# A fused attention and mixture-of-experts layer: four engines' loops written out, and the router logits as plain fp32 products

## The chip, the cores and the metric

The kernel runs on one core of a Trainium2 chip. The metric is the device time of one execution, in microseconds. Three runs of the kernel before gave 713.79, 714.98 and 717.17 us; the median is 714.98 us.

## The reference, cut to what matters

The input is x, 16 batches of 256 rows of 256 features, in fp32. A small vector per batch gives shifts, scales and gates (sa, ca, ga for the attention, sb, cb, gb for the feed-forward part).

```
h = layernorm(x) * (1 + ca) + sa
x = x + ga * attention(h)          # 16 heads, 4 key heads, local block and pooled keys
h = layernorm(x) * (1 + cb) + sb
probs  = softmax(h @ w_router)     # 256 features, 128 experts: the router logits
top 4 of probs -> weights of 8 basis functions, per row
basis  = silu(h @ w_gate) * (h @ w_up)       # 8 blocks of 128
out    = (basis mixed by the weights) @ w_down + shared expert
x = x + gb * out
```

## The kernel before, in words

Rows are taken in 32 tiles of 128. Each batch has two tiles; most of the attention work belongs to the second tile of a batch (the first one's attention result is worked out once in the opening, for all batches). Matrix products run in fp32r. To keep fp32 accuracy each operand is split into a high part (the value cast to fp32r) and a low part (the rest), and a product is three products: `mm3` (L648 to L653) issues high x high (L651), high x low (L652) and low x high (L653).

Each engine has its own instruction stream, written out by hand as a list of steps: `opening()`, then `body(2, ...)`, then a loop over `body(b, ...)` for b from 3 to 14, then `closing()`. The loops stand at L641 (GpSimdE), L1261 (TensorE), L1712 (ScalarE) and L2485 (VectorE). In a loop the body is issued once, with b in a register, so wait values and some addresses are worked out by register instructions. `body(2, ...)` is the same list of steps as straight code with constants, but `real(m0 - 2)` is false there, so VectorE's `f_add` for tile m0 - 2 is left out of it. SyncE, which issues every DMA, has a loop of its own at L426 over b from 2 to 15: per batch it loads the gate rows and value rows and stores two finished tiles.

A body works on three things at once: the attention of batch b (scores, exps, transposed probabilities, values, output projection), the projections of batch b + 1, and the feed-forward part of the tiles m0 = 2b - 3, m1 = 2b - 2 and m2 = 2b - 1. Engines are tied by semaphores alone. In the order of TensorE's body: eight score products (`scores`, a mask product at L881 and an `mm3`; from the fourth on each waits until the exps of three steps before are done), with chunks of the feed-forward part (`f_chunk`, 512 columns) between; the transposed features of tile m1 (`f_features`, L934); the logits of m1 (`f_logits`) and a chunk; the projections of batch b + 1 (`project`); values; transposed probabilities (L897); the features of m2; the logits of m2; the pooled transposes (L914) and the pooled product (L920, which waits for VectorE's `pooled`, L2089); the output projection; and last the transposed coefficients of m2 (`f_coefT`, L972). Then the next body begins with its first score product.

On VectorE a body begins with `normed` (L1810, L1811), `f_coefficients`, `add_first` (L2094), `f_add` of tile m0 - 2 (L2186, L2188), two chunks, `add_attention` (L2099, L2101) and the first maximum (`maxima`, L2046), whose result ScalarE's exps (L1417) need. Later come `rotate_k` and `rotate_q` (L1732 to L1734), `split_probs`, `split_k`, `f_norm`, `f_split`, `split_q`, `split_out`, `f_top4` (L2126 to L2132), `split_v` and `pooled`.

For the router: ScalarE's `f_hidden` writes the features hf2 in fp32 (L1442, semaphore f_hf) and casts them to the high part fh (L1446, semaphore f_hi); VectorE's `f_split` makes the low part fl (L2122, semaphore f_lo). `f_logits` waits for f_lo and issues two `mm3`, so six products of 128 columns into PSUM. VectorE's `f_top4` reads them. The router weights come in the piece "rd" of the weight loads: SyncE loads it into a staging buffer, ScalarE casts the high parts (L1348), GpSimdE subtracts for the low parts (L463).

Of the kernel before, what the change touches and what calls it, by code (L numbers as in the profile page):

```python
# [8 lines left out]
F32R = mybir.dt.float32r  # L9
# [3 lines left out]
P = 128  # L13
B, T, D = 16, 256, 256
# [6 lines left out]
NE, NB = 128, 8  # L21
# [23 lines left out]
A0, A1, A2, A3, AO, FM, FR = 0, 1, 2, 3, 4, 5, 6  # L45


def build(nc, x_in, wq_sem, wk_sem, wq_geo, wk_geo, wv, wo, logit_scale, w_router, w_gate, w_up,
# [18 lines left out]
    with ExitStack() as ctx:  # L67
        def sb(name, shape, dt=F32):
            return ctx.enter_context(nc.sbuf_tensor(name, shape, dt))
# [4 lines left out]
        ps = ctx.enter_context(nc.psum_tensor("ps", [P, 8, 512], F32))  # L74
# [12 lines left out]
        wo_l = sb("wo_l", [P, 8, D], F32R)  # L87
        wgu_h = sb("wgu_h", [P, 2, NCH, 512], F32R)
        wgu_l = sb("wgu_l", [P, 2, NCH, 512], F32R)
        wr_h = sb("wr_h", [P, 2, NE], F32R)  # L90
        wr_l = sb("wr_l", [P, 2, NE], F32R)
        wd_h = sb("wd_h", [P, 3, D], F32R)
        wd_l = sb("wd_l", [P, 3, D], F32R)
        mix = sb("mix", [P, NB])
# [50 lines left out]
        hf2 = stage[1][:, 768:1024].rearrange("p (h n) -> p h n", h=2)  # L145
# [92 lines left out]
        S = {n: sem(n) for n in names}  # L238
# [4 lines left out]
        def d_rows(ap):  # L243
            return ap.rearrange("(h p) n -> p h n", p=P)
# [21 lines left out]
        def split_views(name, stg):  # L266

            s3 = halves(stg)
            if name == "kv":
                return [(s3, wqkv_h[:, :, QC:QKV], wqkv_l[:, :, QC:QKV])]  # L270
            if name in ("qs", "qg"):
                e0 = 0 if name == "qs" else 32
                r = []
                for h in range(2):
                    for t in range(2):
                        src = s3[:, h, 256 * t:256 * t + 256].rearrange("p (s j e) -> p j s e", s=2, j=4)
                        dst = [w[:, h, 512 * t:512 * t + 512].rearrange("p (j s e) -> p j s e", j=4, s=2)
                               [:, :, :, e0:e0 + 32] for w in (wqkv_h, wqkv_l)]
                        r.append((src, dst[0], dst[1]))
                return r  # L280
            if name in ("o0", "o1"):
                t = int(name[1])
                return [(stg[:].rearrange("p (j n) -> p j n", j=4), wo_h[:, 4 * t:4 * t + 4, :],
                         wo_l[:, 4 * t:4 * t + 4, :])]
            if name == "rd":
                return [(stg[:, 0:256].rearrange("p (h n) -> p h n", h=2), wr_h[:], wr_l[:]),
                        (stg[:, 256:1024].rearrange("p (k n) -> p k n", k=3), wd_h[:], wd_l[:])]
            if name == "sh":
                s4_ = stg[:].rearrange("p (a h n) -> p a h n", a=2, h=2)
                return [(s4_[:, a], wgu_h[:, :, 0, 256 * a:256 * a + 256], wgu_l[:, :, 0, 256 * a:256 * a + 256])  # L290
                        for a in range(2)]
            a, c0 = (0 if name[0] == "g" else 256), 1 + 2 * int(name[1])
            return [(s3.rearrange("p h (c n) -> p h c n", c=2), wgu_h[:, :, c0:c0 + 2, a:a + 256],
                     wgu_l[:, :, c0:c0 + 2, a:a + 256])]
# [15 lines left out]
        def _(sp):  # L310
# [11 lines left out]
            def load_piece(i):  # L322
                name, stg, s = PIECES[i], stage[i % 2], S[f"stage_ld{i % 2}"]
                s3 = halves(stg)
                if i >= 2:
                    before = PIECES[i - 2]
                    if before[0] == "m":
                        sp.wait_ge(S["mod_ps"], 1)
                    else:
                        sp.wait_ge(S["piece_lo"], SPLIT.index(before) + 1)  # L330
                if name[0] == "m":
                    sp.dma_start(s3, d_rows(wmod)[:, :, 0:512]).then_inc(s, 16)
                elif name == "kv":
                    sp.dma_start(s3[:, :, 0:128], d_rows(wk_sem)).then_inc(s, 16)
                    sp.dma_start(s3[:, :, 128:256], d_rows(wk_geo)).then_inc(s, 16)
                    sp.dma_start(s3[:, :, 256:512], d_rows(wv)).then_inc(s, 16)
                elif name in ("qs", "qg"):
                    sp.dma_start(s3, d_rows(wq_sem if name == "qs" else wq_geo)).then_inc(s, 16)
                elif name in ("o0", "o1"):
                    o4 = stg[:].rearrange("p (j n) -> p j n", j=4)  # L340
                    for k in range(2):
                        sp.dma_start(o4[64 * k:64 * k + 64], wo_rows[k, int(name[1])]).then_inc(s, 16)
                elif name == "rd":
                    sp.dma_start(stg[:, 0:256].rearrange("p (h n) -> p h n", h=2), d_rows(w_router)).then_inc(s, 16)
                    sp.dma_start(stg[:, 256:512], w_down).then_inc(s, 16)
                    sp.dma_start(stg[:, 512:1024].rearrange("p (h n) -> p h n", h=2), d_rows(sw_down)).then_inc(s, 16)
                elif name == "sh":
                    s4_ = stg[:].rearrange("p (a h n) -> p a h n", a=2, h=2)
                    sp.dma_start(s4_[:, 0], d_rows(sw_gate)).then_inc(s, 16)
                    sp.dma_start(s4_[:, 1], d_rows(sw_up)).then_inc(s, 16)  # L350
                else:
                    w, n = (w_gate if name[0] == "g" else w_up), int(name[1])
                    sp.dma_start(s3, d_rows(w)[:, :, 512 * n:512 * n + 512]).then_inc(s, 16)
# [85 lines left out]
        def _(gp):  # L439
# [198 lines left out]

            opening()
            body(2, True, True)  # L640
            with gp.Fori(3, B - 1) as b:  # L641
                body(b, True, True)
            closing()

# [2 lines left out]
        def _(pe):  # L647
            def mm3(out_, lh, ll, rh, rl, start, stop, **kw):  # L648


                pe.matmul(out_, lh, rh, start=start, stop=False, **kw)  # L651
                pe.matmul(out_, lh, rl, start=False, stop=False, **kw)  # L652
                return pe.matmul(out_, ll, rh, start=False, stop=stop, **kw)  # L653
# [294 lines left out]
                ins.then_inc(S["m_ps"], 1)  # L948

            def f_logits(n, u):  # L950
                pe.wait_ge(S["f_lo"], n + 1)
                if real(n - 2):
                    pe.wait_ge(S["mT_lo_r"], n - 1)
                for h in range(2):
                    ins = mm3(ps[:, FM, 256:384], fh[u][:, h, :], fl[u][:, h, :], wr_h[:, h, :], wr_l[:, h, :],
                              h == 0, h == 1)
                ins.then_inc(S["l_ps"], 1)

            def f_down(n):
# [298 lines left out]

            opening()
            body(2, True, True)  # L1260
            with pe.Fori(3, B - 1) as b:  # L1261
                body(b, True, True)
            closing()

# [2 lines left out]
        def _(act):  # L1267
# [441 lines left out]

            opening()  # L1710
            body(2, True, True)
            with act.Fori(3, B - 1) as b:  # L1712
                body(b, True, True)
            closing()

# [2 lines left out]
        def _(ve):  # L1718
# [763 lines left out]
            opening()  # L2482

            body(2, True, True)
            with ve.Fori(3, B - 1) as b:  # L2485
                body(b, True, True)
            closing()

# [60 lines left out]
```

## Time and profile before

| | |
|---|---|
| median of three runs | 714.98 us |
| profiled execution | 709.71 us |
| its span in the trace | 707.9 us |
| TensorE busy | 671.8 us, 4033 products |
| VectorE busy | 557.9 us |
| ScalarE busy | 384.2 us |
| GpSimdE busy | 268.1 us |

The span is what the trace covers; the execution's own time is 1.8 us longer. All rows come from that one execution. Times in rows are microseconds from the span's start, a duration behind a start is in microseconds as well, and "ns" is written where it is meant. A row `[0.17 <-issue]` says that the engine stood idle for 0.17 us before it, and what ended the wait. A product and the load of its weights are two instructions; they stand as PE and PEld, and overlap. Ends of products are modelled, so paces are read from starts.

### The profile page before, as it was taken

Reading aid. Unit: us, or ns where it says so; the run is one execution under the profiler, and the core shown is the slowest. Engines: PE = TensorE matmul, PEld = TensorE weight load, DVE = VectorE, ACT = ScalarE, POOL = GpSimd, SP = SyncE. Lnnn points to the kernel's source line nnn. Section 1 sums busy time; section 2 is a strip of 40 time slices with the busy share of each in tenths; the row PEclk is TensorE's granted clock in tenths of the full one; section 3 lists DMA queues with packets and bytes.
Section 4 is the critical chain, followed back from the end, with each engine's and each line's share of the span. In section 5 each row is a group of like instructions: output and inputs, shape, how many; then the busy total and the mean of one; then the engine's idle time right before and its main releaser. Section 6 shows DMA issues by size and latency. Waiting matters only on the chain.

```text
span 707.9 us, 14208 instructions
## 1 busy us (share of the span) xinstructions
PE 671.8 (95%) x4033; PEld 570.5 (81%) x4033; DVE 557.9 (79%) x1795; ACT 384.2 (54%) x1278; POOL 268.1 (38%) x395
## 2 busy tenths in 40 slices
PE   7999988999999999999999999999999999999986
PEld 5987976888888888887888888888888888887764
DVE  5467255888888888888888888888888888898775
ACT  2776345565655556464637465645556464646331
POOL 5743551334242434252423334242434252433322
PEclk7578597999999999999999999999999999999999
DMA  8631220000101010100000010101010100000000
GB/s 262 207 92 45 75 56 30 1 28 1 37 9 35 7 35 7 35 7 21 21 15 28 0 35 7 35 7 35 7 35 7 35 7 17 26 16 28 17 7 31
DMA packets 24985, 24.95 MB, mean 35 GB/s; under 512 B 2928, under 2 KB 22656, under 8 KB 24960
## 3 DMA queue, kind: packets, MB, share of 16 engines
q1 hardware_dynamic: 24960, 24.65, 11.8%
q8 instruction: 12, 0.20, 0.1%
q14 instruction: 13, 0.11, 0.1%
HBM read 19.84 MB, written 4.80 MB: 35 GB/s over the span
## 4 chain that ended last, share of the span: by engine, by line
PE 55%; DVE 23%; issue 8%; ACT 6%; POOL 2%; SPq 2%; DMA 2%; DVEq 1%; POOLq 0%; ACTq 0%
PE ps L651 15%; PE ps L652 14%; PE ps L653 14%; PE ps L897 3%; DVE prod L2172 3%; DVE both L2159 3%; DVE qT_l L2040 2%; PE ps L881 2%; DVE take L2129 2%; PE ps L767 1%; PE ps L701 1%; ACT kT_h L1404 1%; DVE pT_l L2076 1%; DVE oT_l L2081 1%; POOL rs L535 1%
## 5 line engine op out<-in xcount | busy, mean ns | idle before, releaser
L651 PE MATMUL ps<-wgu_h,fh 128*128 128x512 f32 x320 | 134.5, 420 | 0.0
L652 PE MATMUL ps<-wgu_l,fh 128*128 128x512 f32 x320 | 126.8, 396 | 0.0
L653 PE MATMUL ps<-wgu_h,fl 128*128 128x512 f32 x320 | 126.8, 396 | 0.0
L1417 ACT ACTIVATE probs<-ps,nmax 128x130 f32<-128x130 f32 x256 | 91.4, 373 | 50.2 <-DVE nmax L2046 50.1
L1458 ACT ACTIVATE both<-ps 128x256 f32<-128x256 f32 x160 | 58.5, 383 | 51.4 <-PE ps L653 51.3
L2172 DVE SCALAR_TENSOR_TENSOR prod<-both,w,ps 128x128 f32<-128x128 f32 x256 | 77.6, 345 | 9.7
L546 POOL TENSOR_TENSOR both<-both,prod 128x256 f32<-128x256 f32 x64 | 47.2, 738 | 96.2 <-DVE prod L2172 95.2
L519 POOL TENSOR_TENSOR pp<-probs,rinv 128x24 f32<-128x24 f32 x64 | 14.4, 246 | 154.9 <-DVE rinv L2052 154.9
L653 PEld LDWEIGHTS ps<-wgu_h,fl 128*128 128x128 f32 x320 | 60.4, 189 | 14.6
L2159 DVE SCALAR_TENSOR_TENSOR both<-both,ps 128x256 f32<-128x256 f32 x160 | 66.2, 414 | 6.5 <-ACT both L1458 6.5
L651 PEld LDWEIGHTS ps<-wgu_h,fh 128*128 128x128 f32 x320 | 60.8, 190 | 8.4 <-DVE prod L2172 0.3
L652 PEld LDWEIGHTS ps<-wgu_l,fh 128*128 128x128 f32 x320 | 60.8, 190 | 7.9
L522 POOL TENSOR_TENSOR probs<-probs,rinv 128x1024 f32<-128x1024 f32 x32 | 60.9, 1904 | 0.0
L2046 DVE TENSOR_REDUCE nmax<-ps 128x2 f32<-128x260 f32 x128 | 50.8, 416 | 11.9 <-PE ps L653 11.8
L1417 ACT ACTIVATION_READ_ACCUMULATOR probs<-ps,nmax 128x1 f32 x256 | 53.5, 209 | 0.0
L1423 ACT CAST pT_h<-ps 128x512 fp32r<-128x512 f32 x64 | 37.6, 587 | 21.2 <-PE ps L897 20.4
L651 PE MATMUL ps<-kT_h,qT_h 128*128 128x260 f32 x128 | 48.6, 380 | 0.0
L2076 DVE TENSOR_TENSOR pT_l<-ps,pT_h 128x512 fp32r<-128x512 f32 x64 | 43.2, 675 | 3.6 <-ACT pT_h L1423 3.4
L651 PE MATMUL ps<-wqkv_h,hh 128*128 128x256 f32 (+1 forms) x128 | 45.4, 354 | 0.0
L652 PE MATMUL ps<-wqkv_l,hh 128*128 128x256 f32 (+1 forms) x128 | 43.9, 343 | 0.0
L653 PE MATMUL ps<-wqkv_h,hl 128*128 128x256 f32 (+1 forms) x128 | 43.6, 340 | 0.0
L881 PE MATMUL ps<-mask,id 128*128 128x260 bf16 x128 | 37.2, 291 | 5.9 <-ACT probs L1417 4.2
(332 smaller groups left out, 1923.4 us busy)
## 6 DMA issues: line engine op xcount, KB each, us to landing
x<-in_L_attn_x_dram SPq DMA_DIRECT2D x8, 512.0 KB, 7.4
out_dram<-x SPq DMA_DIRECT2D x32, 128.0 KB, 1.8
gate_a<-gates SPq DMA_DIRECT2D x16, 128.0 KB, 3.7
gate_f<-gates SPq DMA_DIRECT2D x16, 128.0 KB, 3.1
upd<-vw SPq DMA_DIRECT2D x16, 96.0 KB
both<-in_L_attn_Wo_dram SPq DMA_DIRECT2D x4, 256.0 KB, 3.8
both<-in_L_ffn_w_gate_dram SPq DMA_DIRECT2D x2, 512.0 KB, 3.8
both<-in_L_ffn_w_up_dram SPq DMA_DIRECT2D x2, 512.0 KB, 3.9
```

Of the source, the lines that this page charges most:

```text
L522: gp.tensor_tensor(probs[:, 8 * t:8 * t + 8, 0:P], probs[:, 8 * t:8 * t + 8, 0:P], scale.to_broadcast([P, 8, P]), ALU.mult).then_inc(S["p_ ...
L546: gp.tensor_tensor(acc, acc, prod[:, k - 1, :], ALU.add).then_inc(S["mix_sum"], 1)
L651: pe.matmul(out_, lh, rh, start=start, stop=False, **kw)
L652: pe.matmul(out_, lh, rl, start=False, stop=False, **kw)
L653: return pe.matmul(out_, ll, rh, start=False, stop=stop, **kw)
L881: pe.matmul(o, id16[:], mask16[:], start=True, stop=False)
L1417: ins = act.activation(probs[:, h, :], ps[:, A0 + g % 3, NK * s:NK * s + NK], ACT.Exp, bias=nmax[:, h:h + 1], accum_out=psums[:, h:h + 1])
L1458: act.activation(th[(k + u) % 2], ps[:, FR + (k + u) % 2, 0:256], ACT.Tanh, scale=0.5).then_inc(S["th_ready"], 1)
L2046: ve.tensor_reduce(nmax[:, 2 * g:2 * g + 2], ps[:, A0 + g % 3, 0:2 * NK].rearrange("p (s k) -> p s k", k=NK), X, ALU.max, negate=True).the ...
L2076: ve.tensor_tensor(pT_l[:, s, :], ps[:, A3, :], pT_h[:, s, :].bitcast(F32), ALU.subtract).then_inc(S["pT_lo"], 1)
L2159: ve.scalar_tensor_tensor(act_g[r], th[r], 1.0, bank[:, 0:256], ALU.add, ALU.mult).then_inc(S["ag_ready"], 1)
L2172: ins = ve.scalar_tensor_tensor(prod[:, k - 1, P * i:P * i + P], act_g[r][:, P * i:P * i + P], w8[u][:, 2 * (k - 1) + i:2 * (k - 1) + i + ...
```

## The change

The loops over bodies 3 to 14 on GpSimdE, TensorE, ScalarE and VectorE become Python loops, so that each of the twelve bodies is issued as straight code with constants. SyncE's loop stays. The router weights are loaded into an fp32 buffer wr of their own, and are no longer split. `f_logits` waits for f_hf in place of f_lo, and issues two fp32 products of hf2 and wr in place of six fp32r products.

```diff
-        wr_h = sb("wr_h", [P, 2, NE], F32R)
-        wr_l = sb("wr_l", [P, 2, NE], F32R)
+        wr = sb("wr", [P, 2, NE])
...
             if name == "rd":
-                return [(stg[:, 0:256].rearrange("p (h n) -> p h n", h=2), wr_h[:], wr_l[:]),
-                        (stg[:, 256:1024].rearrange("p (k n) -> p k n", k=3), wd_h[:], wd_l[:])]
+                return [(stg[:, 256:1024].rearrange("p (k n) -> p k n", k=3), wd_h[:], wd_l[:])]
...
                 elif name == "rd":
-                    sp.dma_start(stg[:, 0:256].rearrange("p (h n) -> p h n", h=2), d_rows(w_router)).then_inc(s, 16)
+                    sp.dma_start(wr[:], d_rows(w_router)).then_inc(s, 16)
...
             body(2, True, True)
-            with gp.Fori(3, B - 1) as b:
+            for b in range(3, B - 1):
                 body(b, True, True)
...
             def f_logits(n, u):
-                pe.wait_ge(S["f_lo"], n + 1)
+                pe.wait_ge(S["f_hf"], n + 1)
                 if real(n - 2):
                     pe.wait_ge(S["mT_lo_r"], n - 1)
                 for h in range(2):
-                    ins = mm3(ps[:, FM, 256:384], fh[u][:, h, :], fl[u][:, h, :], wr_h[:, h, :], wr_l[:, h, :],
-                              h == 0, h == 1)
+                    ins = pe.matmul(ps[:, FM, 256:384], hf2[:, h, :], wr[:, h, :], start=h == 0, stop=h == 1)
                 ins.then_inc(S["l_ps"], 1)
...
-            with pe.Fori(3, B - 1) as b:
+            for b in range(3, B - 1):
...
-            with act.Fori(3, B - 1) as b:
+            for b in range(3, B - 1):
...
-            with ve.Fori(3, B - 1) as b:
+            for b in range(3, B - 1):
```

## Rows read from the trace of the kernel before

**Rows 1.** The page, busy time and share of the span:

```profile
PE 671.8 (95%) x4033; PEld 570.5 (81%) x4033; DVE 557.9 (79%) x1795; ACT 384.2 (54%) x1278; POOL 268.1 (38%) x395
```

**Rows 2.** Stretches: length, then busy time (instructions) by engine, granted clock, DMA:

```profile
141.18:178.51 37.33, 36.63 (x231) 31.56 (x229) 31.93 (x101) 21.38 (x74) 13.76 (x21) 1.00 0.04 14
...
330.83:368.80 37.97, 37.01 (x229) 31.55 (x230) 32.27 (x104) 21.42 (x75) 13.76 (x21) 1.00 0.07 20
...
634.57:707.90 73.33, 63.01 (x356) 50.65 (x353) 55.39 (x180) 29.21 (x96) 24.01 (x38) 1.00 0.08 23
```

**Rows 3.** Waits of the weight loader, 216.84 to 634.57: total us, times, longest:

```profile
PEld ps L881 <- ACT probs L1417: 7.7, 11, 0.7
PEld ps L881 <- issue: 7.1, 22, 0.4
PEld ps L934 <- DVE both L2117: 7.0, 11, 0.7
PEld ps L920 <- issue: 4.1, 11, 0.4
```

**Rows 4.** Timeline of TensorE at the edge from body 6 to body 7:

```profile
330.39 0.27 PE L972 MATMUL ps<-tab,exco 128*128 128x128 f32 x1
330.83 0.28 PE L881 MATMUL ps<-mask,id 128*128 128x260 bf16 x1 [0.17 <-issue]
...
334.30 0.28 PE L881 MATMUL ps<-mask,id 128*128 128x260 bf16 x1 [0.23 <-ACT probs L1417]
```

**Rows 5.** Timeline of TensorE at the start of body 2, straight code:

```profile
141.07 0.27 PE L972 MATMUL ps<-tab,exco 128*128 128x128 f32 x1
141.17 0.27 PE L881 MATMUL ps<-mask,id 128*128 128x260 bf16 x1
...
144.22 0.28 PE L881 MATMUL ps<-mask,id 128*128 128x260 bf16 x1
```

**Rows 6.** Timeline of VectorE, first maximum in body 2 and body 7:

```profile
142.86 0.42 DVE L2046 TENSOR_REDUCE nmax<-ps 128x2 f32<-128x260 f32 x1
...
329.07 0.43 DVE L2186 TENSOR_TENSOR updf<-ps,gate_f 128x256 f32<-128x256 f32 x1
...
332.98 0.42 DVE L2046 TENSOR_REDUCE nmax<-ps 128x2 f32<-128x260 f32 x1
```

**Rows 7.** Timeline of VectorE and TensorE late in body 7:

```profile
364.96 0.29 DVE L2089 TENSOR_TENSOR ppT<-ps,ppT 32x128 fp32r<-32x128 f32 x1
...
365.35 0.36 PE L920 MATMUL ps<-vw_r,ppT 96*128 96x256 f32 x1 [0.20 <-issue]
```

**Rows 8.** DMA queues: packets, MB, share; body 2, then 216.84 to 634.57 (all of its rows):

```profile
q8 instruction: 1, 0.02, 0.2%
...
q1 hardware_dynamic: 9181, 8.36, 6.6%
```

**Rows 9.** Timeline of TensorE, the logits in body 7 and the chunk behind:

```profile
343.38 0.31 PE L651 MATMUL ps<-wr_h,fh 128*128 128x128 f32 x1
...
344.08 0.45 PE L651 MATMUL ps<-wgu_h,fh 128*128 128x512 f32 x1
```

**Rows 10.** Timeline of TensorE, fp32 products of 68 columns, and that stretch's clock:

```profile
33.57 1.06 PE L701 MATMUL ps<-tab,upd 128*128 128x68 f32 x4
34.43 1.06 PE L701 MATMUL ps<-tab,shared 128*128 128x68 f32 x4
...
30.00:34.00 4.00, 4.00 (x19) 3.91 (x20) 1.76 (x6) 4.00 (x11) 0.49 (x1) 0.50 0.44 109
```

**Rows 11.** Timeline of TensorE, output projection, products of 256 columns:

```profile
366.13 0.28 PE L653 MATMUL ps<-wo_h,oT_l 128*128 128x256 f32 x1
...
367.20 0.28 PE L653 MATMUL ps<-wo_h,oT_l 128*128 128x256 f32 x1
```

**Rows 12.** Timeline of TensorE in the opening, first logits:

```profile
115.39 0.47 PE L651 MATMUL ps<-wr_h,fh 128*128 128x128 f32 x1 [1.86 <-DVE fl L2122]
```

**Rows 13.** Timeline of GpSimdE in the opening, low part of the router weights:

```profile
49.01 0.72 POOL L463 TENSOR_TENSOR wr_l<-both,wr_h 128x256 fp32r<-128x256 f32 x1 [3.42 <-ACT wd_h L1348]
```

## The prediction

> **What bounds the kernel now.** I read the page's busy shares first. TensorE is busy for 95% of the span [rows 1], so what matters is which engine makes it wait, and where. The table of stretches, cut at the first scores product of each body, is next [rows 2]: body 2, which is already straight code, takes 37.33 us; body 7, in the middle of the loop, takes 37.97 us. The twelve looped bodies run from 178.51 to 634.57, so 456.06 us, 38.0 each. The clock column says 1.00 in both, so the clock does not explain the 0.64 us. The last part, 73.33 us, is straight code already.
>
> The list of who waited for whom, over eleven looped bodies, shows four places where the weight loader stands idle [rows 3]: the score products for "issue" (two of these per body), the score products for ScalarE's exps, the feature transposes L934 for VectorE, and the pooled product L920. The idle times there are 0.65, 0.70, 0.64 and 0.37 us per body; they overlap other work, so I price them by start times below.
>
> The start times of TensorE at the body's edge are in [rows 4]. From the last transpose of a body (L972, 330.39) to the next body's mask product (330.83) 0.44 us pass; at a straight edge it is 0.10 us: in [rows 5] the same product starts at 141.17, right behind L972 at 141.07. A back edge costs 0.34 us. From 330.83 to the fourth score product at 334.30 it is 3.47 us, against 3.05 us in the straight body (141.17 to 144.22). That stall of 0.42 us is VectorE's lateness: its first maximum starts 2.15 us behind the body's first product in the loop (332.98) and 1.69 us behind it in body 2 (142.86) [rows 6], and scores(b,3) waits for the exps that follow it.
>
> **The change part by part. (1) Straight code on four queues.** It removes the branch (0.34 us on TensorE's path at each of 11 back edges, 3.7 us) and the register arithmetic for each wait value and dynamic address. On VectorE that arithmetic sits in small gaps: in the rows between the pooled split and the first maximum I see ppT at 364.96 and, one body period of 38.0 us after 332.98, the next maximum at 370.98, so 6.02 us. Step by step against body 2's timeline, five gaps are shorter there: the denominator to add_first by 0.22 us, the two halves of f_add and of add_attention by 0.12 us each, the chunks' steps by 0.1 us, add_first to f_add by 0.1 us: about 0.6 us. Against that, body 2 has one step less: the update of tile m0-2, two operations of 0.43 us of which the first stands at 329.07 [rows 6], 0.9 us. So body 2 alone does not prove that the stall goes. I therefore measure from the last common point. L920 waits for the pooled split (364.96 plus its 0.29 us, L920 at 365.35) [rows 7]. From L920, TensorE needs 3.45 us to the edge at 368.80 in the loop, 3.11 us without the branch, and 3.05 us more to the fourth scores: 6.16 us. VectorE needs 6.02 - 0.6 = 5.42 us to the first maximum, then 1.32 us to the exps' release (332.98 to 334.30), less the 0.39 us by which L920 starts later: 6.35 us. So 0.2 us of the 0.42 us stall stays and 0.22 us goes, in 12 bodies 2.6 us. Straight code is worth 3.7 + 2.6 = 6.3 us.
>
> The rest of the body does not gain: the waits at L934 and L920 [rows 3] hang on chains that run through ScalarE, GpSimdE and long VectorE steps, in whose shadow the arithmetic lies, so I let them stay as they are. On the other queues, GpSimdE and ScalarE lose their arithmetic too; both have slack, and I put them at nothing. SyncE keeps its loop, and all its DMAs keep their places.
>
> Straight code must be fetched. In the stretch from 216.84 to 634.57 the list of DMA queues has data packets only; body 2 has its instruction packet of 16 KB on TensorE's queue [rows 8], and ran faster, so I price the fetch at 0. Its cover is the 37 us that a body lasts.
>
> The Trainium skill ("Runtime: NRT & Kernel Launch", Instruction fetch mechanics) says that a taken branch to a target outside the two-page window stalls for a fetch. With such a stall on each edge the sum would rise by more; the trace disagrees, since no instruction packet moves in the loop. Its "Advanced Engine Details and Errata" (Control Flow Timing) gives 108 ns for a compare-and-branch; by that the edges would be worth 1.2 us in all instead of 3.7 us.
>
> **(2) Router products.** Before, one tile's logits are six products of 128 columns. They start at 343.38 and the chunk behind them at 344.08 [rows 9]: 0.70 us, of which the first takes a little more, so 0.112 us each and 0.67 us. After, there are two fp32 products. The trace has real fp32 products, and each shows as two pairs of weight load and product (L978, L701). So four pairs replace six. What does a 128-column fp32 pair cost? No row has it. Lower end: the weight load's pace, 0.112 us, so 0.45 us per tile. Upper end: the 68-column fp32 products at granted clock 0.50, the 1.2 GHz level, start 0.215 us apart (33.57 to 34.43, four of them) [rows 10]; if all of that were columns, 128 columns at 2.4 GHz would be 0.20 us, so 0.80 us per tile. Nearest row: the 256-column products of the output projection, 0.119 us apart (366.13 to 367.20, nine of them) [rows 11]. The 68-column pace is explained by the weight load at half clock, so I take 0.114 us, 0.46 us per tile, a gain of 0.21 us.
>
> A rule that speaks against it: the Trainium skill ("FP8 and Floating Point Precision", TensorE Precision Notes) says that true fp32 takes four passes through the array. Three fp32r passes become four, so if columns set the pace, each tile would cost a third more, +0.22 us instead of -0.21 us. The wait-free six products above pace at twice what 128 columns need, so I hold columns not to be the limit; no run so far shows it.
>
> Where does the gain reach the path? The first tile of a body (m1) lies in the half where TensorE is never held up: 0.21 us, in bodies 2 to 14, 13 x 0.21 = 2.7 us. The second tile (m2) lies between rotate_q and L920, where the pooled split is due next: its 0.21 us becomes a longer wait at L920. So 0. In the closing there are four tiles on a path that is mostly TensorE: 0.8 us.
>
> **(3) The new wait.** The logits now wait for f_hf, not for f_lo two steps later. In the loop they waited for neither. In the opening they did: at 115.39, after 1.86 us idle [rows 12], and the first product took 0.47 us where it takes 0.31 us in the loop [rows 9], a sign of the lower clock; at the low clock's pace [rows 10] six are 6 x 0.215 = 1.3 us. Now they fit inside that idle time, since the chunk behind them still needs the low part: 1.3 us. The second opening tile stands ahead of a wait for VectorE: 0.
>
> **(4) Removed splits.** GpSimdE's subtraction of 0.72 us [rows 13], and ScalarE's cast of the same 128x256 piece. ScalarE waits for TensorE soon after, and GpSimdE's end releases a load whose data are used tens of microseconds later. I put both at 0; without that cover they would give some 1 us.
>
> **Sum.** 6.3 + 2.7 + 0.8 + 1.3 = 11.1 us. The profiled execution took 709.71 us (its span is 707.9), so 698.6 us for such a one. The median of the runs shown is 714.98 us, 5.3 us above it; I forecast against the median, **703.9 us**.
>
> **The rivals.**
> 1. *VectorE stays late* (chance 0.18). The update of 0.9 us that body 2 lacks takes back what the registers gave, and all of the 0.42 us stall stays. For it: by the working above VectorE is late by 0.2 us even so. Against: 0.6 us of counted gaps. 2.6 us less gain: 706.5 us.
> 2. *fp32 pairs cost their columns* (0.12). With 0.80 us per tile instead of 0.46, it is 0.34 us dearer on the 18 tiles counted above (13 in bodies, 4 in the closing, 1 in the opening), 6.1 us: 710.0 us. For it: the columns' share of the 0.215 us is unknown. Against: six products of 128 columns pace with the weight load. By the four-pass rule of the Trainium skill's page named above it would be 0.43 us on as many tiles, 711.6 us.
> 3. *More than forecast* (0.12). The second tile's gain reaches the path too (2.5 us), and the opening's slow-clock stretch shortens, because TensorE idles less ahead of it (up to 3 us): 698.5 us.
> 4. *Instruction supply, the slower side* (0.05). Twelve more bodies of straight code on four queues need about two 16 KB packets each on TensorE's queue and some smaller ones on the others. If each of the 24 large ones holds TensorE up by 0.46 us, the gain is gone; at 0.75 us, 18 us in all, it is 7 us slower, 722 us. Against it: body 2 and the closing run this way without a gap.
> 5. *The change does less than it says* (0.03): loop costs were hidden behind VectorE after all, and only the logits' gain shows: 710 to 712 us.
>
> **How the numbers follow.** The forecast (0.50) has its own range, 701.5 to 706. Rivals 1 and 2 lie above it, 3 below. The range 697.5 to 710.5 holds the forecast and most of rivals 1 to 3, with some 1 to 2 us of spread between runs. It leaves out rivals 4 and 5. No change means within 0.5%, 711.4 to 718.6 us, about what a measurement of this kernel can tell. Only rival 4 at its full price is slower: 0.05. Rival 5, a mild rival 4 and the tail of rival 2 are the same: 0.08. Faster: 0.87.
>
> **What would show it.** In the profile after: a body of about 37.3 us; 0.10 us at the edge between L972 and the mask product; the fourth score product 3.05 to 3.25 us behind the first; four wr pairs within 0.46 us; a wait at L920 that grew by 0.2 us; in the opening the first chunk right at its low part's release. Wrong would be: gaps of TensorE called "issue" at places that move from body to body (fetch), wr pairs 0.2 us apart (columns), or a fourth score product still at 3.4 us (VectorE).

## The result, and the profile after

| | before | after |
|---|---|---|
| median | 714.38 us (706.67 to 717.17) | 690.89 us (685.24 to 694.04) |
| profiled execution | 709.71 us | 689.04 us |
| TensorE busy | 671.8 us, 4033 products | 656.9 us, 3967 products |

Each median is of four runs; the ratio is 0.968 [0.958, 0.978]. Here and below, medians are of all runs of a kernel, and ratios leave out a run that lies more than 1.5% above the fastest of its kernel. The change is faster by 23.5 us, or 20.7 us from one profiled execution to the other. The forecast was 11.1 us, and the time, 690.89 us, lies 6.6 us below the range.

The stretches of after, cut as in [rows 2] (body 2, body 7, the closing), and then the twelve bodies 3 to 14 together; behind the two ends of a stretch stands its length:

```profile
138.86:175.30 36.44, 35.95 (x226) 31.13 (x224) 31.75 (x104) 21.25 (x74) 13.74 (x21) 1.00 0.04 14
321.53:358.11 36.58, 36.10 (x227) 31.15 (x224) 31.95 (x104) 21.24 (x74) 13.72 (x21) 1.00 0.07 21
614.00:687.30 73.30, 62.57 (x348) 49.92 (x345) 55.39 (x180) 29.14 (x96) 23.98 (x38) 0.98 0.08 23
...
175.31:614.01 438.70, 433.18 (x2691) 373.75 (x2688) 383.06 (x1236) 254.95 (x888) 164.95 (x253) 1.00 0.08 22
```

The twelve bodies took 456.06 us before and take 438.70 us: 17.4 us of the 20.7. Body 2 gives 0.9 us (37.33 to 36.44) although it was straight code already. The opening with bodies 0 and 1 gives 2.3 us. The closing, from its first score product to the end of the span, gives 0.1 us (73.36 to 73.25).

The waits of the weight loader over eleven of these bodies, as in [rows 3] (total us, times, longest):

```profile
PEld ps L932 <- DVE both L2114: 7.6, 11, 0.7
PEld ps L879 <- ACT probs L1414: 4.6, 11, 0.4
PEld ps L879 <- issue: 3.0, 11, 0.3
PEld ps L857 <- POOL early L506: 0.2, 1, 0.2
```

Three of the four waits of before are here: the features (L932 now, 7.0 us before), ScalarE's exps (4.6 us in place of 7.7), and "issue" (3.0 in place of 7.1). The fourth is gone. **The wait at the pooled product, 4.1 us before, does not show at all**, where I had forecast that it would grow. The edge from body 6 to body 7, as in [rows 4]:

```profile
321.43 0.27 PE L969 MATMUL ps<-tab,exco 128*128 128x128 f32 x1
321.53 0.27 PE L879 MATMUL ps<-mask,id 128*128 128x260 bf16 x1
...
324.75 0.28 PE L879 MATMUL ps<-mask,id 128*128 128x260 bf16 x1
```

The edge is 0.10 us and the fourth score product starts 3.22 us behind the first: both as forecast. The logits, and the pooled product of the same body:

```profile
333.91 0.61 PE L953 MATMUL ps<-wr,both 128*128 128x128 f32 x4
334.27 0.48 PE L649 MATMUL ps<-wgu_h,fh 128*128 128x512 f32 x1
...
354.89 0.28 PE L651 MATMUL ps<-wd_h,mT_l 128*128 128x256 f32 x1
355.01 0.30 PE L918 MATMUL ps<-vw_r,ppT 96*128 96x256 f32 x1
355.15 0.28 PE L649 MATMUL ps<-wo_h,oT_h 128*128 128x256 f32 x1
```

Four pairs stand in the row of L953. Its 0.61 us runs from the first start to the last end, and one product shows some 0.28 us, so the starts are (0.61 - 0.28) / 3 = 0.11 us apart, the pace that the prediction took. L918 follows the product ahead of it by 0.12 us (355.01 behind 354.89). It waits for nobody.

**Where the missing gain was.** L918 reads ppT, which VectorE writes behind its `f_top4`. These are VectorE's operations on m2's logits in body 7, in the timeline of before; `take` is the copy of the four largest logits of each row:

```profile
362.94 0.29 DVE L2127 MAX8 top<-ps 128x8 f32<-128x128 f32 x1
363.26 0.88 DVE L2129 COPY take<-top 128x4 f32<-128x4 f32 x1
364.18 0.15 DVE L2131 TENSOR_SCALAR nm<-top 128x1 f32<-128x1 f32 x1
```

GpSimdE's two operations at that time, in the same kernel; the first works on the value rows, the second is the first chunk sum of a tile:

```profile
362.70 0.73 POOL L529 TENSOR_TENSOR vw_r<-upd,vw_r 32x256 fp32r<-32x256 f32 x1 [5.57 <-ACT vw_r L1436]
363.39 0.72 POOL L543 TENSOR_TENSOR both<-prod 128x256 f32<-128x256 f32 x1
```

VectorE in the kernel after:

```profile
353.05 0.29 DVE L2124 MAX8 top<-ps 128x8 f32<-128x128 f32 x1
353.38 0.38 DVE L2126 COPY take<-top 128x4 f32<-128x4 f32 x1
353.79 0.15 DVE L2128 TENSOR_SCALAR nm<-top 128x1 f32<-128x1 f32 x1
...
354.57 0.29 DVE L2086 TENSOR_TENSOR ppT<-ps,ppT 32x128 fp32r<-32x128 f32 x1
```

And GpSimdE in the kernel after:

```profile
352.93 0.72 POOL L527 TENSOR_TENSOR vw_r<-upd,vw_r 32x256 fp32r<-32x256 f32 x1 [5.57 <-ACT vw_r L1433]
353.62 0.72 POOL L541 TENSOR_TENSOR both<-prod 128x256 f32<-128x256 f32 x1
```

`take` copies four numbers per row. For the first tile of a body it takes 0.17 us in both kernels. Before, the second tile's takes 0.88 us and ends at 364.14, just as GpSimdE's second operation ends (363.39 + 0.72 = 364.11). After, it takes 0.38 us and ends at 353.76, 0.11 us behind the end of GpSimdE's first operation (352.93 + 0.72 = 353.65), so it no longer waits for the second. The second shows no delay from it: it is recorded from 353.62 on and lasts 0.72 us, as before. Below, `take` is called held when it ends behind the second operation, and free when it ends behind the first.

The Trainium skill ("SBUF — State Buffer", SBUF: two separate sides) says that VectorE and GpSimdE share a pair of ports, and that of a GpSimdE operation and a VectorE operation of certain kinds the one that starts first has the pair for its whole instruction. The traces agree in that `take` ends only behind GpSimdE's operation that started ahead of it. Before, it also stood behind the second one, which is recorded as starting 0.13 us later than `take`. The ports themselves are not to be seen in a trace. Not every VectorE operation is held: the multiplication of 128x1 behind `take` runs at 353.79 beside GpSimdE's second operation, and lasts 0.15 us there as it does at 364.18 beside none.

### The profile page after: what moved, and what is told of

Same layout as the page of the kernel before. It is cut to its first block, busy times and chain, and to the rows that moved or that the text cites. A ratio compares the mean times of both kernels' runs of the same rounds, so it can differ in the third digit from the quotient of the medians.

```text
span 687.3 us, 12620 instructions
## 1 busy us (share of the span) xinstructions
PE 656.9 (96%) x3967; PEld 562.5 (82%) x3969; DVE 552.0 (80%) x1795; ACT 381.0 (55%) x1277; POOL 267.0 (39%) x394
## 4 chain that ended last, share of the span: by engine, by line
PE 78%; DVE 8%; ACT 6%; POOL 2%; SPq 2%; DMA 2%; issue 2%; POOLq 0%; ACTq 0%; DVEq 0%
PE ps L649 21%; PE ps L651 20%; PE ps L650 20%; PE ps L879 2%; PE ps L895 2%; PE ps L953 2%; DVE kT_l L2026 2%; PE ps L699 1%; PE ps L765 1%; PE ps L932 1%; ACT kT_h L1401 1%; ACT oT_h L1424 1%; POOL rs L533 1%; ACT pT_h L1420 1%; PE ps L945 1%
## 5 line engine op out<-in xcount | busy, mean ns | idle before, releaser
L527 POOL TENSOR_TENSOR vw_r<-upd,vw_r 32x256 fp32r<-32x256 f32 x16 | 11.6, 724 | 76.3 <-ACT vw_r L1433 76.3
```

## The experiments

The length of a body in the middle of the twelve is steady to about 0.1 us within a run. Over twelve bodies the kernel after and two near copies of it below average 36.56 us each. So I judge by body lengths, and by the twelve bodies together. Whole runs of one kernel differ by several microseconds: the profiled executions have 49 to 78 us at a granted clock of 0.50 (the 1.2 GHz level), most of it ahead of body 2, and none of it in bodies 2 to 14. Lengths given here are distances between first score products. The kernels with one loop written out, and those with added waits, were run once each, profiled.

**Straight code alone, and the logits alone.** First the four loops written out with the router's split products kept; then the new logits with the loops kept.

```diff
-            with gp.Fori(3, B - 1) as b:
+            for b in range(3, B - 1):
...
-            with pe.Fori(3, B - 1) as b:
+            for b in range(3, B - 1):
```

> The kernel before with its four loops written out; the router stays split. Theory A (a VectorE copy of 128x4, take, is held up by GpSimdE in the kernel before, 0.88 to 0.98 us where 0.17 us is its length, and the logits edit set it free): straight code alone leaves the hold, as it does in the straight body 2 of before; take stays at 0.9 us or more, a body is 37.3 to 37.5 us (edge -0.34, fourth score product -0.23), and the kernel gains 6 to 8 us. Rival B (straight code set take free): take falls to about 0.4 us, a body is 36.9 to 37.1 us, and the gain is 11 to 13 us.

> The kernel before with the fp32 router products alone; all loops stay. Theory A: take falls to about 0.4 us here too; a body loses 0.22 us twice for the products and 0.4 us at the pooled product, 37.1 to 37.2 us, gain 10 to 12 us and up to 2 us more in the opening. Rival B: take stays at 0.88 us, a body is 37.8 us, and the gain is 3 to 5 us.

Straight code: 697.84 us, ratio 0.982 [0.975, 0.988] to the kernel before, which had a median of 709.71 us beside it. Logits: 706.63 us, ratio 0.997 [0.992, 1.001]. The twelve bodies with straight code alone:

```profile
179.74:622.10 442.36, 436.48 (x2739) 378.61 (x2737) 383.14 (x1237) 255.61 (x888) 165.64 (x253) 1.00 0.08 22
```

The twelve with the new logits alone:

```profile
172.27:625.71 453.44, 438.81 (x2690) 373.59 (x2689) 387.91 (x1237) 256.48 (x888) 165.29 (x253) 1.00 0.07 20
```

Straight code alone gives 13.7 us of the 17.4, and `take` is 0.38 us in it. The logits in a looped kernel give 2.6 us, `take` stays at 0.88 us, and the wait at the pooled product takes up the second tile's gain: over eleven bodies it is 6.3 us there, where it was 4.1. So theory A fell and rival B held: straight code frees `take`; the earlier arrival of the logits does not.

**Is it the form of the copy?** Perhaps the hold depends on `take` being a copy. One line was changed to a multiplication, in the kernel before and in the one after:

```diff
-                ve.tensor_copy(take[:, 0:4], top8[:, 0:4]).then_inc(S["take_ready"], 1)
+                ve.tensor_scalar(take[:, 0:4], top8[:, 0:4], 1.0, None, ALU.mult).then_inc(S["take_ready"], 1)
```

> The kernel before, where take is written by a tensor_scalar multiplication with 1.0 in place of a copy, nothing else. Theory A, the copy form needs what GpSimdE holds and the other form does not: the second take of a body falls from 0.88 us to about 0.17 us, the pooled product starts some 0.4 us earlier and the fourth score product loses its 0.4 us wait, so a body is 37.2 to 37.6 us and the gain 5 to 10 us. Rival C (any VectorE operation there waits for the GpSimdE one, whatever its form): take stays at 0.9 us and the time is the same within 1 us.

> The changed kernel with the same edit of take. Theory A: the second take falls from 0.38 us to about 0.17 us, but the pooled product no longer waits for VectorE in the changed kernel, so the time is that of the changed kernel within 2 us. Rival C: take stays at 0.38 us, same time.

In the kernel before: 708.96 us, ratio 0.997 [0.993, 1.000], `take` 0.88 us, a body 38.0 us. In the one after: 692.5 us, `take` 0.38 us, a body 36.56 us. This multiplication is held just like the copy. No other form of `take` was tried.

**One queue at a time.** Each of the four loops was written out alone, in the kernel before.

> The kernel before with GpSimdE's loop alone written out. Theory D (two GpSimdE operations that its loop hands over back to back, the low part of the value rows and the first chunk sum, keep VectorE's take out for both; in GpSimdE's straight stream take gets in between them): take falls from 0.88 us to about 0.38 us, the pooled product starts 0.36 us earlier, a body is 37.5 to 37.7 us, time 4 to 6 us less. Rival E (it is VectorE's own loop): take stays at 0.88 us, a body stays at 38.0 us.

> The kernel before with VectorE's loop alone written out. Its register gaps go: the first maximum comes 0.5 to 0.6 us earlier behind the pooled split, and the fourth score product loses its 0.4 us wait. Theory D: take stays at 0.88 us, a body is 37.5 to 37.7 us. Rival E: take falls to 0.38 us as well, a body is 37.2 to 37.3 us.

> The kernel before with TensorE's loop alone written out. The edge shrinks from 0.44 us to 0.10 us, but the fourth score product waits for VectorE, which does not come earlier: its distance from the first grows from 3.47 us to 3.8 us. A body is 37.9 to 38.0 us, no gain of more than 1.5 us. If the edge were worth its 0.34 us by itself, a body would be 37.65 us.

> The kernel before with ScalarE's loop alone written out. ScalarE has slack; a body is 37.9 to 38.0 us and take stays at 0.88 us. If ScalarE's register work were on the path of the exps, the fourth score product would come 0.1 to 0.3 us earlier.

| written out | body, us | `take`, us | edge, us | fourth scores behind first, us | gain of 12 bodies, us | run, us |
|---|---|---|---|---|---|---|
| none | 38.0 | 0.88 | 0.41 | 3.47 | 0 | 710.44 |
| GpSimdE | 37.87 | 0.25 | 0.57 | 3.51 | 1.9 | 704.14 |
| VectorE | 37.40 | 1.00 | 0.11 | 3.19 | 7.3 | 698.58 |
| TensorE | 37.99 | 0.89 | 0.11 | 3.80 | 0.2 | 706.89 |
| ScalarE | 37.98 | 0.89 | 0.41 | 3.48 | 0.2 | 706.62 |
| all four | 36.86 | 0.38 | 0.11 | 3.11 | 13.7 | 697.84 |

The edge is the distance from the last transpose of a body to the next body's mask product, in the middle of the twelve. The first run is the kernel before in the batch of the four single loops, and the last is the median of four given above.

GpSimdE's stream alone sets whether `take` is held, which was expected; of the 0.4 us expected from it per body only 0.16 us shows (1.9 / 12), because the looped VectorE is then late at the transposed coefficients and at the edge.

The edge of 0.41 us needs both loops. With TensorE's loop written out it goes, but the time comes back as a longer wait at the fourth scores (3.80 us). With VectorE's loop alone written out it goes too, **although TensorE still loops**, and the stall shrinks with it:

```profile
323.19 0.27 PE L972 MATMUL ps<-tab,exco 128*128 128x128 f32 x1
323.30 0.27 PE L881 MATMUL ps<-mask,id 128*128 128x260 bf16 x1
```

The records of TensorE's instruction queue show why. Its last wait for VectorE ahead of the edge ends 0.63 to 0.66 us ahead of the mask product in the kernel before and 0.70 us ahead in this one, and in both its register work and its branch (0.21 us of it the branch) come behind that wait. In the kernel before only two more products start between the end of the wait and the mask product, so the engine runs dry. With VectorE earlier five start in that time, and they cover the branch. The four single gains sum to 9.6 us, and together they are 13.7.

**Bringing the hold back.** If the hold was worth the missing gain, then the kernel after with the hold must be as slow as the forecast said. Redundant waits on a semaphore that has long been satisfied make GpSimdE pause between its two operations, as its register instructions did in the loop:

```diff
             def mix_sum(n, u, k):
 
+                if k == 2:
+                    for _ in range(4):
+                        gp.wait_ge(S["const_done"], 2)
                 gp.wait_ge(S["chunk_done"], NCH * n + k + 1 + 2)
```

> The changed kernel with four waits on a semaphore that has long had its value, put on GpSimdE ahead of the first chunk sum of each tile. They delay the hand-over of that operation to GpSimdE's engine, as the register work did in the loop. Theory F (what matters is when that operation is handed over while the value-row operation still runs, not that there is a loop): take is held again, 0.8 to 1.0 us instead of 0.38 us, the pooled product waits again, and a body is 36.8 to 37.0 us instead of 36.56 us. Rival G (only the loop, its branch or its register waits, can do it): take stays at 0.38 us, a body stays at 36.56 us.

> The same with twelve such waits. If each delays by 0.05 us or more, the chunk sum is handed over only after the value-row operation has ended; take then gets in first and lasts 0.3 to 0.4 us. Theory F: the hold of the run with four waits is gone again, unless the waits cost less than that. Rival G: as with four, no change.

With four waits the hold is back: `take` 0.98 us, a body 37.20 us, the run 697.75 us. It costs more than the 36.8 to 37.0 us expected. With twelve it is gone: 0.31 us, 36.49 us, 687.17 us, which is 0.07 us per body less than after. So it takes no loop to bring the hold about, and more pause does not mean more hold. Sorted by time, the last pause instruction of GpSimdE ends 0.15 us behind the start of its first operation with four waits, and 0.50 us with twelve; `take` wants to start at 0.45 us. That suggested an order of arrival, and I ran two, eight and twenty-four waits to test it.

> The kernel after with two redundant satisfied waits ahead of GpSimdE's chunk sum (four brought the 0.98 us hold of take and a body of 37.20 us, twelve and none did not). Theory O (order of arrival): with a pause of any size between its two operations GpSimdE stands in the queue of the port as soon as its waits are over, which with two waits is some 0.07 us after the start of vw_r, far ahead of take (0.45 us): take is held about 0.98 us, body 37.2 us. Theory N (the hold needs a minimum of pause): take 0.38 us, body 36.56 us.

> The same with eight waits: they end, at 0.087 us for each pair shown, some 0.33 us after the start of vw_r, still ahead of take at 0.45 us. Theory O: held, take 0.98 us, body 37.2 us. Theory N: also held. Rival Z (the hold is an accident of a few ns that no order explains): free, 0.3 to 0.4 us and 36.5 us, as likely as held.

> The same with twenty-four waits: they end some 1.0 us after the start of vw_r, when take is over, and the chunk sum starts behind them, 0.3 us later than its 0.69. Theory O: take free, 0.3 us, body 36.5 us as with twelve. Rival Z: held or free alike. Should the chunk sum's own lateness matter (nobody on the path waits for it by my reading), the body is longer by up to 0.3 us with take free.

The three runs took 694.25, 696.07 and 695.8 us. The last is not comparable as a whole, since its opening with bodies 0 and 1 took 145.6 us, with more of the low clock than any other. GpSimdE's two operations in body 7 with two waits:

```profile
352.29 0.72 POOL L527 TENSOR_TENSOR vw_r<-upd,vw_r 32x256 fp32r<-32x256 f32 x1 [5.58 <-ACT vw_r L1436]
352.98 0.72 POOL L544 TENSOR_TENSOR both<-prod 128x256 f32<-128x256 f32 x1
```

VectorE's `take` in the same run, which ends at 353.73, behind both:

```profile
352.73 1.00 DVE L2129 COPY take<-top 128x4 f32<-128x4 f32 x1
```

GpSimdE's with twenty-four waits, where the pause puts the second operation off to 360.52:

```profile
359.41 0.72 POOL L527 TENSOR_TENSOR vw_r<-upd,vw_r 32x256 fp32r<-32x256 f32 x1 [5.57 <-ACT vw_r L1436]
360.52 0.74 POOL L544 TENSOR_TENSOR both<-prod 128x256 f32<-128x256 f32 x1 [0.39 <-issue]
```

VectorE's `take` in that run, which asks at 359.86 and is over at 360.17, just behind the end of the first operation (359.41 + 0.72 = 360.13):

```profile
359.86 0.31 DVE L2129 COPY take<-top 128x4 f32<-128x4 f32 x1
```

| waits | pause ends, us after the first operation's start | `take` starts | `take` lasts | body |
|---|---|---|---|---|
| 0 | no pause | 0.45 | 0.38 | 36.56 |
| 2 | 0.07 | 0.44 | 1.00 | 37.20 |
| 4 | 0.15 | 0.46 | 0.98 | 37.20 |
| 8 | 0.33 | 0.46 | 0.99 | 37.17 |
| 12 | 0.50 or later | 0.45 | 0.31 | 36.49 |
| 24 | 1.02 | 0.45 | 0.31 | 36.49 |
| kernel before, looped | 0.42 | 0.56 | 0.88 | 38.0 |

Two waits already bring the hold, so it needs no least pause (theory N), and it was not held or free at random (rival Z). In these runs, behind a pause, the order of arrival decides: a GpSimdE operation whose pause is over before `take` comes goes first, one that comes later goes second. The looped kernels fit: their register work ends 0.13 to 0.43 us behind the first operation's start, `take` comes at 0.44 us or later, and it is held in every body. The run with eight waits has the test inside itself. In eleven of its twelve bodies the pause ends 0.33 us behind the first operation's start, and `take` is held. In body 4 the same pause began 0.29 us later and ended at 0.62 us; there `take`, asking at 0.45 us, took 0.31 us, and the body 36.56 us. With no pause at all `take` gets in between, although GpSimdE's second operation stands right behind the first. Why that case differs is open: I can say only that `take` was free in all bodies of GpSimdE's straight stream without added waits, with `take` starting from 0.44 to 0.59 us.

**Logits under the hold.** One combination is still missing: straight code, split logits, four waits.

> Straight code, router still in three split products (body 36.86 us, take 0.38), with four redundant waits that should bring the hold back. Theory: take about 0.98 us; the pooled product then waits for ppT, so that the second tile's logits (0.22 us) lie under that wait: body about 37.3 to 37.4 us, only 0.1 to 0.2 above the 37.20 of fp32 logits with the hold, where without the hold the two differed by 0.30. If the second tile's gain does not depend on the hold: 37.50, still 0.30 apart.

The run took 698.24 us. Its twelve bodies:

```profile
173.99:622.82 448.83, 440.54 (x2738) 379.32 (x2737) 390.62 (x1236) 256.60 (x888) 165.40 (x253) 1.00 0.08 22
```

The twelve of the run with two waits and the new logits:

```profile
172.13:618.36 446.23, 435.67 (x2690) 374.24 (x2688) 390.49 (x1236) 256.31 (x888) 165.06 (x253) 1.00 0.07 22
```

| twelve straight bodies, us | `take` held | `take` free | the hold costs |
|---|---|---|---|
| split logits | 448.83 | 442.36 | 6.5 |
| fp32 logits | 446.23 | 438.70 | 7.5 |
| the logits give | 2.6 | 3.7 | |

By start times in body 7, with the hold the second tile's logits bring 0.2 us more to the first tile's 0.21 us, and the longer wait at the pooled product takes 0.20 us of it back. Without the hold nothing is taken back there; both tiles bring 0.43 us, less 0.11 us because the fourth scores wait longer.

The 448.83 us can be set beside the kernel with VectorE's loop alone written out, where GpSimdE's own loop makes the hold: its twelve bodies take 448.81 us. So with the hold in place VectorE's loop is all that straight code is worth, as far as these two executions show it, and the other three loops add nothing to it.

**What is next on the path.** Two tries on the kernel after. One puts VectorE's first maximum ahead of `add_attention`, so that the fourth scores are not late; the other gives `f_logits` the old wait for f_lo.

```diff
+                if back:
+                    maxima(b, 0)
                 if looped(b - 1):
                     add_attention(b - 1)
-                if back:
-                    maxima(b, 0)
```

```diff
-                pe.wait_ge(S["f_hf"], n + 1)
+                pe.wait_ge(S["f_lo"], n + 1)
```

> The changed kernel, where VectorE's body takes the first maximum ahead of the attention update (the closing does so already). The fourth score product still waits 0.15 us per body for the exps behind the first maximum, which now come 0.8 us earlier: a body falls from 36.56 to about 36.4 us, 2 us in all. Rival: the attention update and with it the next features come 0.4 us later, and the feature transposes of tile m1 wait for them; then the body stays at 36.5 us or grows.

> The changed kernel, where the logits wait for the low part again, as before; the fp32 products stay. The bodies stay at 36.56 us, since the logits wait for neither semaphore there. In the opening the first logits stand idle again: their four products are no longer hidden, 0.45 to 0.9 us, and with the longer idle time the stretch of low clock behind it may return, 1 to 2 us more. Body 1 is 31.5 to 33 us instead of 31.0. Rival: the opening's gain is the products' alone; body 1 stays at 31.0 to 31.3 us.

The first: 690.73 us, bodies of 36.56 us as before it, so no gain. Its waits of the weight loader:

```profile
PEld ps L932 <- DVE both L2114: 7.8, 11, 0.7
PEld ps L879 <- issue: 6.0, 22, 0.3
PEld ps L857 <- POOL early L506: 0.2, 1, 0.2
```

The wait for the exps (4.6 us) has gone, and the fourth scores start at 3.08 us in place of 3.22. But of the 0.14 us 0.09 are back 6.7 us into body 7, and the rest bit by bit behind it. This was the rival's outcome; that VectorE, busy for 31.95 us of a body of 36.58, is late elsewhere for what it does ahead is my reading, and not shown.

The second: 689.29 us, bodies of 36.56 us, as after. Body 1 took 32.29 us against 31.00, with a stretch of 3.4 us at granted clock 0.50 from 113.5 on, which the profiled execution of after lacks. More on body 1 stands below, under the opening.

## Why the prediction was wrong

**The step that failed** is the sentence "The rest of the body does not gain: the waits at L934 and L920 [rows 3] hang on chains that run through ScalarE, GpSimdE and long VectorE steps, in whose shadow the arithmetic lies, so I let them stay as they are", together with the line that puts GpSimdE's own arithmetic at nothing because it has slack. For L934 it held: the wait is 7.6 us where it was 7.0. For L920 it did not: 4.1 us became nothing, where the prediction had a wait that grows by 0.2 us per body. GpSimdE has slack, but its register instructions between two operations decided whether VectorE's `take` waited for the second, and so this copy of four numbers stood 0.88 us in the chain to ppT. That was worth 7.5 us in the twelve bodies. I had read the start of ppT [rows 7], and not the lengths of the operations ahead of it. A copy of 128x4 that takes 0.17 us for one tile and 0.88 us for the other was there to be seen.

The split of the twelve bodies, by the experiments:

| term | forecast, us | measured, us |
|---|---|---|
| straight code with the hold: edges and scores stall | 6.3 | 456.06 - 448.83 = 7.2 |
| logits, while the hold lasts | 12 x 0.21 = 2.5 | 448.83 - 446.23 = 2.6 |
| the hold goes | 0 | 446.23 - 438.70 = 7.5 |
| sum | 8.8 | 17.4 |

So the two terms that I worked out came near in size, and the third, which I set at nothing, was the largest. But the first term's mechanism was only half right, as the first point says. Point by point:

- **Edges.** Forecast 0.34 us each, read at one edge; most edges of before measured 0.41 us, so 0.30 us goes at each. The prediction booked these as the price of TensorE's own branch, 3.7 us in all. The runs say otherwise: TensorE's loop written out alone gave 0.2 us in twelve bodies, and VectorE's alone took the edges away with TensorE's loop in place, for 7.3 us, as much as all four loops with the hold kept. Edge and stall were one lateness, VectorE's. The sum of 6.3 us came near 7.2 because it was taken along TensorE's path through the edge and the fourth scores together; its division into a price of the branch and a price of the stall was wrong.
- **The scores stall.** Forecast 0.22 us, measured 0.27 us with the hold kept (3.47 to 3.20). Rival 1, that VectorE stays late, did not come; the remainder of 0.2 us was right: 3.22 us against 3.05.
- **First tile's logits.** Forecast 0.21 us, measured 0.23 us by start times, from the product ahead of the logits to the second product of the chunk behind. Rival 2, that columns set an fp32 pair's cost, fell: 0.11 us per pair, no more than a pair of the split product took. What happens inside a pair, four passes or not, no run here shows.
- **Second tile's logits.** Forecast 0 because L920 would take it. That is what happened while the hold lasted (0.20 of 0.21 us). With the hold gone it reached the path. This half of rival 3 came true, for a reason that rival 3 did not name, and it was worth 1.1 us net (3.7 - 2.6), not 2.5.
- **Body 2.** Forecast 0.21 us, measured 0.89 us. It was the clearest sign: body 2 was straight before, yet its `take` lasted 0.98 us. Of GpSimdE's two operations there the second, the chunk sum, already belongs to the loop, and the loop's first register instructions stand between the two. With the hold kept (two waits) body 2 took 37.05 us, 0.28 us less than before, and with the hold gone but the logits split 36.85 us, 0.48 us less.
- **Opening.** Forecast 1.3 us, 141.18 - 138.86 = 2.3 us in the profiled pair. Over all eighteen profiled executions the opening and bodies 0 and 1 take 135 to 146 us, with the averages of split logits (138.9 us, eight) and of fp32 logits (138.6 us, ten) alike; so the total is not resolved. Body 1 alone is: 32.5 to 33.9 us in the eight with split logits, 31.0 to 32.8 us in the nine with fp32 logits that wait for f_hf, on average 33.1 and 31.4. That is 1.7 us, near the 1.3 forecast, but in part by luck: the forecast had nothing for a shorter low-clock stretch. Of the nine, five have no stretch at granted clock 0.50 inside body 1; of the eight, none is without one. Where one of 3.4 us lies inside it, body 1 takes 32.5 us with split logits (four executions) and 31.6 to 31.9 with fp32 logits (three, with the tail of an earlier stretch besides), so 0.6 to 0.9 us or a little more comes without the clock. The rest goes with the low-clock stretches, which are shorter or absent, as rival 3 had it; what makes them so was not tested. The run in which the fp32 logits wait for f_lo has such a stretch too, and took 32.29 us.
- **Closing.** Forecast 0.8 us, measured 0.1 us (73.36 and 73.25 us). TensorE's busy time fell by 0.4 us there (63.01 to 62.57), and waits took most of it. Over all profiled executions the closing varies from 73.1 to 74.7 us, on average 73.9 with split and 73.6 with fp32 logits, so that some 0.3 us of gain is possible and 0.8 is not borne out.
- **Instruction supply** (rival 4) did not come: bodies 3 to 14 are all 36.53 to 36.58 us long. Instruction packets rose from 12 and 13 in the whole execution to 32 and 31, on the two queues that carry them:

```profile
q8 instruction: 32, 0.52, 0.3%
q14 instruction: 31, 0.25, 0.1%
```

No instruction packet moved while the loops ran, so the runs neither show nor refute a stall for a fetch at a branch.

Those terms make the 20.7 us of the profiled pair. The medians are 23.5 us apart, with an interval on the ratio of one per cent to either side, and the 2.8 us between the two figures lie within it.

## What to carry to other kernels

Ahead of a wait that you leave in place, read the duration of every operation in the chain that ends it, and compare each with the same operation elsewhere: one that is several times longer than its twin may well be held by somebody, and what moves that somebody can move the wait. An engine with slack is still not to be priced at nothing when its operations can hold up those of a busy one. A gap at one engine's branch is not yet the price of the branch: ask first who is late ahead of it. And price a part twice, with the neighbouring waits as they are and with them gone: here the logits were worth 2.6 or 3.7 us, and the single loops 9.6 us against 13.7 together.

## What the runs showed of the hardware

- A VectorE copy of 0.17 us took up to 1.01 us beside two GpSimdE operations of 0.72 us, and ended 0.03 us behind the second. Behind a pause in GpSimdE's stream the first to ask went first, so that two redundant waits there cost 0.64 us per body (36.56 to 37.20). Without a pause the copy ended 0.11 us behind the first operation.
- A multiplication of 128x4 by 1.0 was held just as long as the copy (0.88 us). A multiplication of 128x1 was not held (0.15 us beside a GpSimdE operation).
- TensorE's branch at the loop's end shows as 0.21 us in its instruction queue, with no instruction packet moved in the loop. The edge was 0.41 us where two products covered what came behind the last wait for VectorE, and 0.11 us, as in straight code, where five did.
- An fp32 product of 128 columns shows as two pairs at 0.11 us each. So the logits of a tile, two such products, take 0.45 us, where six fp32r products took 0.67 us.
